# AdaLN block with retrieval attention and a routed FFN: Wo's copies ahead of the last modulation pieces, and FFN banks preset with x2 over gate plus bias

### Which function is being tuned?

```python
mod = (silu(c) @ Wmod).reshape(2, 6, 1, 512)          # c: (2, 512)
sa, ca, ga, sb, cb, gb = mod[:, 0], ..., mod[:, 5]
ga = (2 * (ga >= 0) - 1) * maximum(abs(ga), 0.25)     # gb the same way
h = layernorm(x) * (1 + ca) + sa                      # x: (2, 512, 512)
q = elu(h @ Wq.T + bq) + 1                            # 8 heads of 128 are used
ret = (q @ M) / (q @ z + 1e-6)                        # per head
x = x + ga * (repeat(ret, 4) @ Wo.T)                  # Wo: (512, 4096)
h = layernorm(x) * (1 + cb) + sb
base = h @ base_W.T + base_b
w = top-8 of softmax(h @ router_W.T + router_b), mapped to 8 experts
lora = 2 * sum_e ((h @ A[e].T) * w[e]) @ B[e].T
x = x + gb * (base + lora)
```

### Which lines change?

The sync engine waits until the third copy of Wo (second half) has landed before it loads the last three pieces of Wmod and the FFN weights. The rows of those three pieces are made behind units 10, 12 and 14 (before: 7, 9 and 12). The second gate's columns are made once the units are over, its transpose within the projection of tile 0, and its row, with a reciprocal of batch 1's gate added (12 rows for 8), behind `den_rows(1)`. For tiles 4 to 7, GpSimd makes x2 / gate + bias, ScalarE copies that into the FFN's banks, and the gate's multiplication by VectorE yields the output; tiles 0 to 3 stay as they were.

```diff
-MOD_STEPS = {2: 2, 8: 3, 10: 4, 13: 5}
+MOD_STEPS = {2: 2, 11: 3, 13: 4, 15: 5}
+MODT_STEPS = {3: 2, 11: 3, 13: 4, 15: 5}
...
             for a in range(2):
                 sp.dma_start(wosum[:, 4 * a:4 * a + 4, :], wo_d[0][:, a]).then_inc(wo_in[0][a], 16)
+            sp.wait_ge(wo_in[2][1], 16)
             for name in ITEMS[5:10]:
                 load(name)
...
             def gate_rows(g):
                 sp.wait_ge(grow_ready, g + 1)
-                sp.dma_start(gscr[g], grow[0:B * KC, g, :]).then_inc(gate_out[g], 16)
+                n = g_rows(g)
+                sp.dma_start(gscr[g, 0:n], grow[0:n, g, :]).then_inc(gate_out[g], 16)
                 sp.wait_ge(gate_out[g], 16)
-                sp.dma_start(gates[:, g, :, :].rearrange("p b n -> p (b n)"),
-                             gscr[g:g + 1].rearrange("a r t -> a (r t)").broadcast_to([P, B * HID])).then_inc(gate_in[g], 16)
+                sp.dma_start(gate_rep[:, B * g:B * g + n // KC, :].rearrange("p b n -> p (b n)"),
+                             gscr[g:g + 1, 0:n].rearrange("a r t -> a (r t)").broadcast_to([P, n * P])).then_inc(gate_in[g], 16)
...
+            def preset(t):
+                if t == TPB:
+                    pool.wait_ge(gate_in[1], 16)
+                    pool.wait_ge(bias_in, 16)
+                if t >= TPB + 2:
+                    pool.wait_ge(bias_set, 2 * (t - 2) + 2)
+                pool.wait_ge(x2_ready, t + 1)
+                pool.tensor_tensor(xb(t)[:, 0:HID], x_sb[:, t, :], inv_gate, ALU.mult).then_inc(pre_mul, 1)
+                pool.wait_ge(pre_mul, t - TPB + 1)
+                pool.tensor_tensor(xb(t)[:, 0:HID], xb(t)[:, 0:HID], fbias[:, 0:HID], ALU.add).then_inc(pre_ready, 1)
...
-                if u in (6, 15):
-                    gate_row(u // 15)
+                if u == 6:
+                    gate_row(0)
...
             for s in range(TILES):
                 if s == 0:
                     den_rows(1)
+                    gate_row(1)
...
             def ffn_out(t):
-                tmp = et[:, ffn_et(t), :]
+                dst = et[:, 1, :] if t < TPB else x_sb[:, t, :]
...
-                    dve.tensor_tensor(dst, src, gates[:, 1, b, cols], ALU.mult).then_inc(fg_ready, 1)
-                    if t == TILES - 1:
-                        dve.wait_ge(fg_ready, 2 * t + half + 1)
-                        dve.tensor_tensor(x_sb[:, t, cols], src, x_sb[:, t, cols], ALU.add).then_inc(res_last, 1)
-
+                    ins = dve.tensor_tensor(dst[:, cols], ffn_bank(t)[half][:, 0:n], gates[:, 1, b, cols], ALU.mult)
+                    ins.then_inc(fg_ready if t < TPB else out_ready, 1)
+
+            gate_cols(1)
             for s in range(TILES):
...
                 project(s, last[:2])
+                if s == 0:
+                    gate_transpose(1)
                 project(s, last[2:])
```

More of the change, by code:

```diff
@@ L55 @@
 LB_AT = 3 * HID
+GROWS = (B + 1) * KC
 def build(nc, x_d, c_d, wmod_d, wq_d, bq_d, z_d, wo_d, m_d, fw_d, lb_d, fb_d, map_d, out_d):
@@ L60, in build @@
         dscr = nc.dram_tensor("dscr", (HEADS, S), F32, kind="Internal").ap()
-        gscr = nc.dram_tensor("gscr", (2, B * KC, P), F32, kind="Internal").ap()
+        gscr = nc.dram_tensor("gscr", (2, GROWS, P), F32, kind="Internal").ap()
         rscr = nc.dram_tensor("rscr", (HEADS, S), F32, kind="Internal").ap()
@@ L90, in build @@
         rrow = sb("rrow", [P, S], F32R)
-        gates = sb("gates", [P, 2, B, HID])
+        gate_rep = sb("gate_rep", [P, 2 * B + 1, HID])
+        gates = gate_rep[:, 0:2 * B, :].rearrange("p (g b) n -> p g b n", g=2)
+        inv_gate = gate_rep[:, 2 * B, :]
         mrow = sb("mrow", [P, HID])
@@ L103, in build @@
         mods = sb("mods", [P, 4, KC, B])
-        gcol = sb("gcol", [P, 3, B, KC])
+        gcol = sb("gcol", [P, 4, B, KC])
         grow = sb("grow", [P, 2, P])
@@ L162, in ffn_bank @@
             return ps_main if t == TILES - 2 else ps_ffn[t % 2 if t < TILES - 2 else 0]
-        def ffn_et(t):
-            return 0 if t == TILES - 2 else 1
         def bc_bank(n):
@@ L200, in build, with g_rows, xb @@
         hwT_done, hwh_ready, hwl_ready, l_done = sem("hwT_done"), sem("hwh_ready"), sem("hwl_ready"), sem("l_done")
-        fg_ready, res_ready, res_last, out_in = sem("fg_ready"), sem("res_ready"), sem("res_last"), sem("out_in")
+        fg_ready, res_ready, out_ready, out_in = sem("fg_ready"), sem("res_ready"), sem("out_ready"), sem("out_in")
+        tail_in, pre_mul, pre_ready = sem("tail_in"), sem("pre_mul"), sem("pre_ready")
         block = ctx.enter_context(nc.Block())
         item = {name: i for i, name in enumerate(ITEMS)}
+        def g_rows(g):
+            return (B + g) * KC
+        def xb(t):
+            return ring[:, slot("rb0") if t % 2 else slot("rb1"), 0:FW]
         def slot(name):
@@ L289, in _ @@
                 load(name)
-            for t in range(TILES):
-                if t < TILES - 1:
+            for t in range(TILES - 1):
+                if t < TPB:
                     sp.wait_ge(res_ready, t + 1)
-                    sp.dma_start(out_d[t], x_sb[:, t, :]).then_inc(out_in, 16)
+                else:
+                    sp.wait_ge(out_ready, 2 * (t - TPB) + 2)
+                sp.dma_start(out_d[t], x_sb[:, t, :]).then_inc(out_in, 16)
             for half, cols in enumerate((slice(0, FH), slice(FH, HID))):
-                sp.wait_ge(res_last, half + 1)
+                sp.wait_ge(out_ready, 2 * (TPB - 1) + half + 1)
                 sp.dma_start(out_d[TILES - 1][:, cols], x_sb[:, TILES - 1, cols]).then_inc(out_in, 16)
@@ L392, in _ @@
             pool.tensor_tensor(lbs[1], lb_raw, lbs[0].bitcast(F32), ALU.subtract).then_inc(lbl_ready, 1)
+            def preset(t):
[8 more added lines that the diff above has]
+                pool.tensor_tensor(xb(t)[:, 0:HID], xb(t)[:, 0:HID], fbias[:, 0:HID], ALU.add).then_inc(pre_ready, 1)
             def residual(t):
                 pool.wait_ge(fg_ready, 2 * t + 2)
-                pool.tensor_tensor(x_sb[:, t, :], et[:, ffn_et(t), :], x_sb[:, t, :], ALU.add).then_inc(res_ready, 1)
+                pool.tensor_tensor(x_sb[:, t, :], et[:, 1, :], x_sb[:, t, :], ALU.add).then_inc(res_ready, 1)
             for s in range(TILES):
@@ L402, in _ @@
                     q_split(n)
-                if s >= 3:
+                if 3 <= s < 3 + TPB:
                     residual(s - 3)
-            residual(TILES - 3)
-            residual(TILES - 2)
+                if s == TPB - 1:
+                    pool.wait_ge(qn_ready, UNITS)
+                    for t in range(2):
+                        pool.tensor_scalar(xb(t)[:, HID:FW], fbias[:, HID:FW], 1.0, 1.0, ALU.mult, ALU.mult).then_inc(tail_in, 1)
+                if s >= TPB:
+                    preset(s)
         @block.scalar
@@ L488, in gate_row @@
                 act.wait_ge(growT_done, g + 1)
-                act.activation(grow[0:B * KC, g, :], ps_mod[0:B * KC, 0:P], ACT.Copy).then_inc(grow_ready, 1)
+                act.activation(grow[0:g_rows(g), g, :], ps_mod[0:g_rows(g), 0:P], ACT.Copy).then_inc(grow_ready, 1)
             def den_rows(b):
@@ L520, in bias_init @@
                 else:
-                    act.wait_ge(fg_ready, 2 * (min(t, TILES - 2) - 1))
+                    n = min(t, TILES - 2) - 1
+                    act.wait_ge(fg_ready, 2 * min(n, TPB))
+                    if n > TPB:
+                        act.wait_ge(out_ready, 2 * (n - TPB))
+                if t == TPB:
+                    act.wait_ge(tail_in, 2)
+                if t >= TPB:
+                    act.wait_ge(pre_ready, t - TPB + 1)
+                start = xb(t) if t >= TPB else fbias
                 for half in (1, 0):
-                    act.activation(ffn_bank(t)[half][:, 0:FH], fbias[:, half * FH:(half + 1) * FH],
+                    act.activation(ffn_bank(t)[half][:, 0:FH], start[:, half * FH:(half + 1) * FH],
                                    ACT.Copy).then_inc(bias_set, 1)
@@ L658, in gate_cols @@
                 dve.wait_ge(modT_done, 3 * g + 3)
-                raw, sign, lim = (gcol[:, i, :, :] for i in range(3))
+                raw, sign, lim = gcol[:, 0, :, :], gcol[:, 1, :, :], gcol[:, 0, :, :]
                 step(dve.tensor_reduce(raw, ps_mod[:, :].rearrange("p (k q r) -> p r k q", k=KC, q=4)[:, 0:B, :, :], AX.X, ALU.add))
@@ L662, in gate_cols @@
                 step(dve.scalar_tensor_tensor(out=lim, in0=raw, scalar=4.0, in1=sign, op0=ALU.mult, op1=ALU.mult))
-                dve.scalar_tensor_tensor(out=raw, in0=lim, scalar=2.0 * GATE_MIN, in1=sign, op0=ALU.max,
-                                         op1=ALU.mult).then_inc(gcol_ready, 1)
+                ins = dve.scalar_tensor_tensor(out=gcol[:, 2, :, :], in0=lim, scalar=2.0 * GATE_MIN, in1=sign, op0=ALU.max,
+                                               op1=ALU.mult)
+                if g:
+                    step(ins)
+                    ins = dve.reciprocal(gcol[:, 3, 0, :], gcol[:, 2, 1, :])
```

(32 more changed lines are left out.)

### Where does the old version spend its time?

The page is one execution under the profiler, slowest core; times in us unless marked ns, Lnnn a source line. Parts: engine busy times, 40 slices in busy tenths (PEclk is TensorE's granted clock), DMA queues, the critical chain, the costliest instruction groups (busy, mean ns, idle before and its releaser), DMA issues.

```text
span 173.1 us, 2419 instructions
## 1 busy us (share of the span) xinstructions
PE 163.2 (94%) x842; PEld 125.3 (72%) x842; DVE 103.1 (60%) x256; ACT 78.3 (45%) x165; POOL 77.2 (45%) x99
## 2 busy tenths in 40 slices
PE   6978989899999999999999999999999999999990
PEld 2344548688556876466668898898988989899980
DVE  4824772534574376655615798776764646656683
ACT  3025565419944445656311781552543507257410
POOL 2444879800111156254993269997220312202132
PEclk9999999999999999999999999999999999999996
DMA  4999999999999999322000930000101010100104
GB/s 129 361 366 412 423 410 422 418 308 212 216 232 261 219 260 235 94 97 94 28 4 8 346 142 0 0 0 0 64 19 43 0 61 4 62 0 0 61 4 182
DMA packets 7372, 26.82 MB, mean 155 GB/s; under 512 B 1576, under 2 KB 1848, under 8 KB 5184
## 3 DMA queue, kind: packets, MB, share of 16 engines
q1 hardware_dynamic: 6352, 20.37, 31.0%
q0 software_dynamic: 864, 6.29, 17.6%
q10 hardware_dynamic: 144, 0.00, 0.0%
HBM read 24.52 MB, written 2.14 MB: 154 GB/s over the span
## 4 chain that ended last, share of the span: by engine, by line
PE 78%; DMA 8%; POOL 5%; DVE 4%; issue 1%; SPq 1%; ACT 1%; DVEq 0%; ACTq 0%
PE bank L1008 25%; PE bank L936 19%; PE bank L1026 5%; PE bank L1024 5%; PE bank L1025 5%; PE bank L987 4%; DMA ring<-wq_dram 4%; DMA ring<-wmod_dram 4%; POOL WQ L341 3%; PE bank L886 3%; PE bank L1045 3%; PE bank L950 2%; PE bank L921 2%; POOL WQ L334 1%; PE bank L910 1%
## 5 line engine op out<-in xcount | busy, mean ns | idle before, releaser
L936 PE MATMUL bank<-HT,WQ 128*128 128x512 f32 x192 | 48.9, 402 | 2.3 <-ACT HT L433 1.4
L936 PEld LDWEIGHTS bank<-HT,WQ 128*128 128x128 f32 x192 | 34.7, 188 | 15.2 <-issue 3.9
L433 ACT ACTIVATE bank<-bank,mods 128x128 f32<-128x128 f32 (+1 forms) x38 | 16.3, 478 | 21.3 <-PE bank L921 21.3
L1008 PE MATMUL bank<-MW_hi,ql 128*128 128x512 f32 x64 | 25.0, 391 | 0.0
L670 DVE SCALAR_TENSOR_TENSOR sig<-bank,bqs,et 128x512 f32<-128x512 f32 x16 | 12.0, 750 | 20.3 <-ACT et L477 20.3
L475 ACT ACTIVATE et<-bank,bqs 128x512 f32<-128x512 f32 x16 | 11.0, 684 | 25.9 <-PE bank L936 25.9
L1024 PE MATMUL bank<-WQ,HT 128*128 128x328 f32 x64 | 21.2, 331 | 0.0
L1026 PE MATMUL bank<-WQ,HT 128*128 128x328 f32 x64 | 20.0, 313 | 0.0
L315 POOL TENSOR_SCALAR rs<-mv 128x1 f32<-128x1 f32 (+2 forms) x11 | 2.6, 239 | 32.2 <-DVE mv L619 31.9
L395 POOL TENSOR_TENSOR x_sb<-et,x_sb 128x512 f32<-128x512 f32 x7 | 9.1, 1293 | 15.8 <-DVE et L833 15.7
L364 POOL DMA_DIRECT2D wosum<-wo_dram x6 | 5.8, 1033 | 22.9 <-DMA wosum<-wo_dram 22.9
(11 more groups left out here) (133 smaller groups left out, 316.1 us busy)
## 6 DMA issues: line engine op xcount, KB each, us to landing
ring<-wmod_dram SPq DMA_DIRECT2D x6, 1024.0 KB, 9.8
wosum<-wo_dram POOLq DMA_DIRECT2D x6, 1024.0 KB, 11.4
x_sb<-x_dram SPq DMA_DIRECT2D x8, 256.0 KB, 6.9
wosum<-wo_dram SPq DMA_DIRECT2D x2, 1024.0 KB, 10.7
ring<-rscr SPq DMA_DIRECT2D x2, 1024.0 KB, 5.6
out_dram<-x_sb SPq DMA_DIRECT2D x7, 256.0 KB, 2.0
ring<-fw_dram SPq DMA_DIRECT2D x2, 655.0 KB, 15.8
ring<-wq_dram SPq DMA_DIRECT2D x2, 512.0 KB, 9.3
```

Source lines behind the costliest of these rows:

```text
L433: return act.activation(dst, src, ACT.Identity, bias=shift, scale=scale)
L936: ins = pe.matmul(ps_main[u % 2][:, :], WQ[:, w, h, k, :], HT[:, b, half, k, :], start=(half == 0 and k == 0 and w == 0), stop=(half == 1 ...
L1008: ins = pe.matmul(ps_main[t % 2][:, :], lhs, MW[w][:, h, :], start=(h == 0 and a == 0 and w == 0), stop=(h == HEADS - 1 and a == 1))
```

### How long did it take before?

| what | value |
|---|---|
| time, median of 3 runs | 176.22 us (174.97 to 176.88) |
| the profiled execution: its own time, and its span | 174.94 us, 173.1 us |
| PE, DVE, ACT, POOL busy | 94%, 60%, 45%, 45% of the span |
| the accumulating copies of Wo (queue q0): packets' time | 17.6% of 16 engines' span, 6.29 MB in six transfers |
| pieces of Wmod, 1024 KB: median from issue to landing | 9.8 us |
| second gate row, before: written from 78.72, its broadcast read issued at 79.94 | 1.2 us between |
| a gate's broadcast read, 512 KB: median from issue to landing | 3.8 us |

### What happened to the run time?

Run time went up by 10.9%.

The changed kernel took 195.65 us (193.59 to 197.22) against 175.81 us of the kernel before beside it: the ratio is 1.109, with a 95% interval of 1.096 to 1.121. All medians here are over all executions, while the ratios compare only the fast ones of each kernel, so the two differ a little. The change costs about 20 us.

What follows compares the result with a forecast made beforehand. The prediction took TensorE, busy for 94% of the span, to bound the kernel. Its terms, -0.85 + 1.5 + 2.0 = +2.6 us, raised 176.2 to 178.8 us, with a range of 175.4 to 181.6.

Steps and rivals of the forecast that it cites:

- The shorter end: End of the kernel: VectorE's two additions of the last tile go, so the last output leaves about 0.85 us earlier.
- The wait for piece 3: TensorE waits for the held piece 3 of Wmod: 0 to 4 us, taken as 1.5 us.
- The release: Third copy of Wo landed, four half copies needing about 20 us after 32.0, so piece 3's load starts near 53.
- The landing: Load of piece 3 of Wmod, from its start until it is there: 4 to 9 us.
- The arrival: TensorE wants the rows of piece 3 of Wmod where the spreads stood, at 57.8 us.
- The denominators' path: Denominators' write 2.7 to 4.6 us late behind the second gate row; TensorE waits 1.5 to 3.4 us, taken as 2.0.
- The other side: Piece 3 lands by 57.8, denominators' delay stays in slack, only the shorter end is left: 175.4 us; no separate chance given.

### Why was the prediction right in its direction and wrong in its size?

It forecast 178.8 us, in a range up to 181.6, as the sum of a shorter end (-0.85), a wait for piece 3 of Wmod (+1.5) and a wait behind the later denominators (+2.0). The measured time was 195.65 us. The range was also narrower than its own terms: with the upper ends of both waits, 4 and 3.4 us, the sum is 182.8 us. The measured time lies far beyond either.

**Main cause.** The sync engine's wait for the third copy of Wo holds the last pieces of Wmod until 57.2 us. TensorE, at 94% the bound of the kernel, stands 11.8 us for the first of them and then works at 0.66 of its full clock up to 75 us. Without that one wait the changed kernel took 181.05 us, 14.6 us less. The same wait alone, put into the kernel before (175.17 us), made it 201.72 us. The rest is the second gate's row ahead of the denominators in the same queue: with that row sent later the changed kernel took 4.9 us less, and with both edits 175.97 us, 19.7 us less.

**The shorter end: right.** The forecast took VectorE's last two additions off the end, 0.85 us. From the last tile but one's gate product to the last output it took 1.50 us instead of 2.41.

**The wait for piece 3: the mechanism right, the term mis-sized, 1.5 us against 14.6.** The forecast saw that TensorE could come to this piece of Wmod before it had landed, and took 1.5 us from a span of 0 to 4. This is the step that failed, in four parts:

- The release. It was put near 53 us, on the reckoning that four half copies need about 20 us without the ring's traffic beside them. They were ready at 57.2, and before at 59.9. The occupation was read rightly: by the same reckoning it is 21.2 us in the changed kernel (two thirds of 16.4% of 193.6). But the four took 24.9 us from the first issue, since each half is issued only when the same half of the copy before has landed. With the pieces away the copies went on at nearly the same pace, and the transfer rate from 32 to 57 us fell from 263 to 184 GB/s.
- The landing. It was put at 4 to 9 us; it took 11.1. The profile before showed a median of 9.8 us for such a piece, and here three pieces were issued together beside two more halves of Wo.
- The arrival. TensorE came at 56.5 and not at 57.8, because two pieces' rows, of 1.0 us each, were no longer ahead of it.
- The clock. It was left out. TensorE's granted clock was 0.63 over the stall and 0.66 up to 75 us, and the three steps behind it took 6.54 us (1.93, 1.15 and 3.46), where the same work takes 4.3 us at full clock: 1.07 for the rows (with the wait set on the second copy), 0.48 and 2.73 before. With the wait this makes 11.8 + 2.3 = 14.1 of the 14.6 us. Without the sync engine's wait, the trace has no wait at this place.

The Trainium skill ("TensorE: Matmul & The Clock Gate", Part 1: The HAM clock gate) says that the array's clock is at half rate when idle and is released by activity. The trace agrees: the fall goes with 12.3 us in which TensorE was busy for 0.55.

From the profile before alone the term would have been much nearer. The third copy landed at 59.9, and the piece needs 9.8 us: 69.7, less 57.8, is 11.9 us. That this meets the 11.8 us so closely is in part luck: the release came 2.7 us sooner, the landing took 1.3 us longer and TensorE came 1.3 us sooner. The error was to assume that what is held back makes the copies fast, and then to take a value from the low end of the range.

**The denominators' path: right in kind, 2.0 us against 4.9.** The denominators of the second batch go through DRAM and come back as broadcast rows. The forecast had their write go out 2.7 to 4.6 us late behind the second gate row, gave it a slack of 1.2 us, and looked for the wait at the projection of tile 4. In the trace the write went out 3.2 us late and was 1.5 us slower to come back, 4.7 in all. The gate read beside it was 768 KB, not the 640 KB of the forecast. But TensorE met the delay earlier, at the layer norm's transpose of tile 2 (1.2 us) and at the routing weights of tile 0 (2.8 us). VectorE does its work in program order, and it stood 3.1 us for the broadcast rows ahead of both of these. Its eight scalings by these rows then took 7.2 us, against 5.2 before, which the forecast did not have. Checking only the last consumer of a late value misses what queues behind its first. With the gate row sent behind the denominators the kernel took 190.77 us, 4.9 less, and the scalings took 5.3 us. Of the 4.9 us, 4.0 are the two waits, and from 128 to 141 us the granted clock was 0.87.

**The other side.** The forecast's case for 175.4 us, only the shorter end left, needed the piece to land by 57.8, when it was only issued at 57.2. With the wait removed and the gate row moved, the kernel reached 175.97 us, the same as before within the interval (0.999 to 1.007). So GpSimd's additions for tiles 4 to 7, for which the forecast put nothing, cost no more than about 1 us. A wait of 0.6 us ahead of unit 8's query, which the moved rows used to fill, was missed as well.

### What carries over to other kernels?

A wait placed in a DMA queue delays everything behind it in program order. Price it as the release's time, plus the landing as measured under traffic, less the moment when the bound engine wants the data. Take the release from the trace as it is, unless a window shows that the transfers waited for would really use the freed bandwidth. When a load is put ahead of another, ask what waits for each. Here nothing waited for Wo's copies: TensorE's folds never did before, while the pieces behind the wait were on TensorE's path. The stall of 11.8 us cost about 2.3 us more in clock.

### What did the runs show of the hardware that was not expected?

The accumulating copies are slow by themselves. In the changed kernel, with next to no other traffic, a half copy of 1 MB landed about every 5 us once the first had (issues that follow a landing at 41.65, 46.53, 51.63 and 57.48 us), and 32 to 57 us show 184 GB/s at a DMA share of 0.93, while plain loads before reached 421 GB/s at 1.03. Divided by the share, that is 198 against 409 GB/s, so the copies move bytes at about half the rate for the same busy share.

Very small VectorE operations took up to nine times as long beside GpSimd. The gate's columns in the kernel after (timeline of VectorE, and GpSimd's split of the FFN weights beside it):

```profile
97.92 4.71 POOL L400 TENSOR_TENSOR HT<-ring,WQ 128x655 fp32r<-128x655 f32 x3
...
100.57 0.54 DVE L699 TENSOR_SCALAR gcol<-gcol 128x8 f32<-128x8 f32 x1
101.14 1.51 DVE L700 SCALAR_TENSOR_TENSOR gcol<-gcol 128x8 f32<-128x8 f32 x1
102.58 1.63 POOL L400 TENSOR_TENSOR WQ<-ring,WQ 128x655 fp32r<-128x655 f32 x1
102.69 1.54 DVE L701 SCALAR_TENSOR_TENSOR gcol<-gcol 128x8 f32<-128x8 f32 x1
```

The kernel before, with GpSimd idle:

```profile
73.17 0.17 DVE L662 SCALAR_TENSOR_TENSOR gcol<-gcol 128x8 f32<-128x8 f32 x1
73.37 0.17 DVE L663 SCALAR_TENSOR_TENSOR gcol<-gcol 128x8 f32<-128x8 f32 x1
```

The two with two inputs in SBUF last as long as a whole operation of GpSimd. The Trainium skill ("SBUF — State Buffer", who interferes with whom) says that a VectorE instruction with two SBUF inputs contends with a GpSimd instruction that reads SBUF, and these rows agree, 1.5 against 0.17 us. That this was the only reason was not tested by a run of its own. These slow operations explain little of the gate row's lateness: the TensorE product ahead of the columns' transpose began at 104.01, products follow each other every 0.23 us there, and the transpose began at 104.50. VectorE's scalings by the broadcast rows have two inputs in SBUF too. In the changed kernel the fourth took 1.78 us, against a median of 0.69. It began at 120.44, just behind an operation of GpSimd of 1.55 us that began at 120.12. With the gate row alone moved, GpSimd's like operation began 0.36 us after the four scalings were done, and they took 2.49 us.
